# Two adjacency tiles loaded ahead of the first table's stores in a two-layer graph attention kernel

## The edit

The loads of tiles 0 and 1 (four halves) are issued right behind those of x, before any store. The loads of tiles 2 and 3 then stand behind the stores of groups 5, 7, 9 and 11, where all eight loads of tiles 0 to 3 stood behind the stores of the odd groups, 1 to 15. The sums and the packing of tiles 0 and 1 are done at groups 5, 7, 9 and 11 in place of 9, 11, 13 and 15. A wait in a branch for other inputs, which these inputs don't take, is added too.

```diff
+        FREE = 4
...
+            for t in range(2):
+                for h in range(2):
+                    load_half(t, t, h)
             for g in range(GROUPS):
                 store_h(g, g % 2)
-                if g % 2:
-                    load_half(g // 4, g // 4 % 2, g // 2 % 2)
+                if g > FREE and g % 2 and g < FREE + 8:
+                    load_half(g // 4 - FREE // 4 + 2, g // 4 % 2 ^ FREE // 4 % 2, g // 2 % 2)
...
-            FREE = 8
-
...
-            pairs(act, 4, FREE, both)
...
             for g in range(FREE, GROUPS):
                 both(g, g % 2)
-                if g % 2:
-                    add_half(g // 4 - FREE // 4, g // 4 % 2, g // 2 % 2)
+                if g % 2 and g < FREE + 8:
+                    add_half(g // 4 - FREE // 4, g // 4 % 2 ^ FREE // 4 % 2, g // 2 % 2)
...
-            FREE = 8
...
-            pairs(pe, 4, FREE, both)
             pe.wait_ge(planes_ready, 1)
             for g in range(FREE, GROUPS):
                 both(g, g % 2)
-                if g % 2:
-                    spread_bits(g // 4 - FREE // 4, g // 4 % 2, g // 2 % 2)
+                if g % 2 and g < FREE + 8:
+                    spread_bits(g // 4 - FREE // 4, g // 4 % 2 ^ FREE // 4 % 2, g // 2 % 2)
```

More of the change, by code:

```diff
@@ L365, in general_sync @@
         def general_sync(sp):
+            for k in range(4):
+                sp.wait_ge(l_gathered[k], 16 * LEFT * (EARLY + AHEAD) // 4)
             sp.wait_ge(g_dTc, 1)
```

## The computation

```python
h = maximum(layernorm(x), 0)
# layer 0: h W, logits leaky(e_src + e_dst) where adj > 0, softmax, times h W, elu
x = x + gat(h, adj, W, a)
h = maximum(layernorm(x), 0)
# layer 1: cosine of (h Wk.T) and (h Wq.T) where adj > 0, softmax, times h, mixed half and half with h
x = x + cos_gat(h, adj, Wq, Wk)
```

## Where the time went without the edit

| | |
|---|---|
| median of 3 runs | 1260.32 us (1257.61 to 1260.58) |
| profiled execution | 1256.95 us, span 1255.2 us |
| DVE, PE, ACT, POOL busy | 75%, 69%, 60%, 60% |
| HBM read, written | 316.08 MB, 12.85 MB |
| adjacency loads | 128 of 2,048 KB |
| stores of the first table | 16 of 264 KB, 4.1 us to landing |

### Its profile

How to read it: one execution, slowest core, us unless ns; L and a number is a source line. 1 busy time by engine, 2 the same in 40 slices (tenths; PEclk the granted TensorE clock), 3 DMA queues, 4 the chain that set the end, 5 groups by cost and what they waited for, 6 DMA issues and landing times.

```text
span 1255.2 us, 25203 instructions
## 1 busy us (share of the span) xinstructions
PE 860.5 (69%) x4120; PEld 582.2 (46%) x4120; DVE 938.3 (75%) x5837; ACT 759.1 (60%) x1249; POOL 748.7 (60%) x819
## 2 busy tenths in 40 slices
PE   3756777777877777768776777776235666677776
PEld 2533444444444444444444444444125566666665
DVE  6766778888888787878887878876334555599998
ACT  4768877888888787878787778873121111133331
POOL 4533445545454545454666566667777777777775
PEclk9777877878787778777778787876557767699998
DMA  7979999999999999999999999962222323333332
GB/s 237 328 249 365 419 394 391 364 387 365 372 378 361 357 369 358 372 379 364 377 370 376 360 370 383 384 256 48 54 51 59 65 64 65 63 71 71 70 72 58
DMA packets 68669, 329.39 MB, mean 262 GB/s; under 512 B 14994, under 2 KB 39956, under 8 KB 52244
## 3 DMA queue, kind: packets, MB, share of 16 engines
q1 hardware_dynamic: 48148, 285.69, 58.2%
q0 software_dynamic: 20480, 43.29, 15.0%
HBM read 316.08 MB, written 12.85 MB: 262 GB/s over the span
## 4 chain that ended last, share of the span: by engine, by line
POOL 31%; DMA 23%; issue 17%; DVE 16%; PE 10%; DVEq 2%; ACT 1%; POOLq 0%; SPq 0%; ACTq 0%
DMA G<-rows,gather_at 19%; POOL room L794 19%; POOL G L794 9%; PE bank L1018 4%; POOL rs L817 2%; DVE top L1181 2%; DMA rows<-stage 2%; DVE collect L1237 2%; DVE at L1184 1%; DMA room<-rows,edge_node 1%; PE bank L1073 1%; PE bank L1065 1%; PE bank L1108 1%; POOL invs L826 1%; PE bank L1101 1%
## 5 line engine op out<-in xcount | busy, mean ns | idle before, releaser
L910 ACT ACTIVATE summed_half<-room 128x4096 uint8<-128x4096 int32 x128 | 461.8, 3608 | 6.8 <-DVE edge_mid L1226 3.9
L794 POOL DMA_INDIRECT G<-rows,gather_at x320 | 310.0, 969 | 157.2 <-issue 84.7
L794 POOL DMA_INDIRECT room<-rows,edge_node x320 | 309.9, 968 | 94.1 <-issue 90.6
L1018 PE MATMUL bank<-room,planes 128*128 128x512 fp8e5 x1024 | 336.8, 485 | 0.0
L1018 PEld LDWEIGHTS bank<-room,planes 128*128 128x128 fp8e5 x1024 | 121.5, 119 | 196.4 <-issue 140.0
L1237 DVE TENSOR_SCALAR collect<-lane,edge_row,weight 128x128 f32<-128x128 f32 x640 | 177.1, 350 | 2.6 <-ACT weight L974 0.4
L892 ACT ACTIVATE away<-edge_mid,neg_mid 128x320 f32<-128x320 f32 x256 | 129.4, 553 | 81.7 <-DVE neg_mid L1332 74.5
L1101 PE MATMUL bank<-H,spread 128*128 (+1 forms) x640 | 108.4, 328 | 99.8 <-DVE spread L1230 99.8
L826 POOL TENSOR_TENSOR invs<-n2s,minus_half 128x2 f32<-128x2 f32 x64 | 52.4, 818 | 172.0 <-DVE n2s L1371 171.9
L974 ACT ACTIVATE weight<-logit 128x5 f32<-128x5 f32 x64 | 13.3, 208 | 230.3 <-DVE logit L1463 230.3
L1061 PE MATMUL bank<-count,tri 128*128 (+1 forms) x128 | 33.5, 332 | 169.5 <-DVE count L1310 169.5
(11 more groups left out here) (154 smaller groups left out, 1315.3 us busy)
## 6 DMA issues: line engine op xcount, KB each, us to landing
room<-in_adj SPq DMA_DIRECT2D x128, 2048.0 KB
G<-rows,gather_at POOLq DMA_INDIRECT x320
room<-rows,edge_node POOLq DMA_INDIRECT x320, 2.7
rows<-stage SPq DMA_DIRECT2D x16, 264.0 KB, 4.1
rows<-stage SPq DMA_DIRECT2D x64, 66.0 KB
out_rows<-hp SPq DMA_DIRECT2D x64, 64.0 KB
w0x<-in_w SPq DMA_DIRECT2D x1, 64.0 KB, 1.9
room<-in_wq SPq DMA_DIRECT2D x1, 64.0 KB, 2.1
```

The lines of the kernel that those rows point to most:

```text
L794: nc.gpsimd.indirect_dma_start(out=rows, out_offset=None, in_=table, in_offset=bass.IndirectOffsetOnAxis(ap=nodes, axis=0)).then_inc(lande ...
L910: nc.scalar.activation(summed_half[:], wide[:, par, h * HALF:(h + 1) * HALF], ACT.Copy, accum_out=entries[:, t, h:h + 1]).then_inc(halves_ ...
L1018: last = nc.tensor.matmul(words[par], planes[:, k], low_byte[:, par, k * WORDS:(k + 1) * WORDS], start=(k == 0), stop=(k == BITS - 1))
```

## Expected

The opening's latencies, then the first layer's adjacency stream at 420 GB/s, were taken to bound the kernel; a 16.5 us stall, less 2.27 us and under one microsecond, left about 13.5 us of delay: 1,273.5 us, range 1,265 to 1,280.

## Timing with the edit

The edit cost 1.1% of the run time.

The changed kernel takes 1272.57 us (median of 4 runs, 1271.85 to 1277.48) against 1258.96 us before (4 runs, 1255.45 to 1260.58): a ratio of 1.0114, 95% interval 1.0089 to 1.0139, or 13.6 us slower.

The account below looks back on a forecast made before the run.

Parts of the forecast that it names:

- the third staging waits for the first store: In the opening: first stores land at about 42 us, third staging stood at 25.38 us, so a stall of some 16.5 us.
- the queue serves in order: In the one queue of loads and stores: the first stores land only after 8.4 MB more, 20 us at 420 GB/s.
- the strongest way to a time that isn't slower: Stores don't wait behind the loads: the 2.27 us wait goes, the stream starts some 4 us earlier, for 1,256 us.
- the same work is left behind the stall: In the opening after the stall: only the half sums stand earlier; a pair of groups with a sum takes 9.3 us.
- 3 us off the stall: At the opening's end: the 2.27 us store wait mostly vanishes, under one microsecond is made ready, leaving about 13.5 us.
- the stream behind the opening gives none back: In the first layer's adjacency stream, bound by transfers: the delay of about 13.5 us stays whole.

## Review

### Why the prediction was right

The main cause: the 8.4 MB of adjacency loaded ahead of the first table's stores keep the first store from landing until 41 us, and ScalarE, which has only two staging buffers, waits 16.23 us for one of them. The whole opening stops with it, and the adjacency stream of the first layer, which begins when the opening ends, begins 16.7 us later (the load of tile 4 at 111.92 us against 95.23). The kernel takes 1272.57 us in place of 1258.96.

- The prediction said that the third staging waits for the first store, which lands at about 42 us, so that the opening stalls by some 16.5 us. That is right: the third staging stood at 41.18 us after 16.23 us of waiting, 15.8 us later than before. With only half of the bytes ahead (one tile), the wait there was 8.57 us and the loss 5.6 us; with a staging buffer for each group, which takes this wait away and leaves the loads ahead, the kernel took 1256.43 us against 1257.41 before (ratio 0.9984, interval 0.9962 to 1.0006). So the wait accounts for the whole loss within these intervals.
- It said that the queue serves in order. That is right for the queue, as the packets show: no table row moved from 24 to 30 us, and some 580 small packets went between 39 and 40 us. But it is not a condition of the loss, as I had made it when I named the strongest way to a time that isn't slower. With the first six stores in ScalarE's own queue ScalarE still waited 16.32 us, and the kernel took 1274.18 us (ratio 1.0118, interval 1.0074 to 1.0162): the queues took turns packet by packet, about 500 bytes of a store against 14,000 of a load.
- It said that the same work is left behind the stall, only with the sums earlier. The times bear this out: with the earlier sums alone, the loads put back, the kernel took 1256.47 us (ratio 0.9995, interval 0.9972 to 1.0018); with the loads alone moved, 1270.49 us (1.0109, interval 1.0063 to 1.0156).
- It took 3 us off the stall, since the old wait of 2.27 us for a store vanishes and a little is made ready in the stall, and so had 13.5 us left at the end of the opening. This term was mis-sized for the changed kernel. The old waits for stores, 2.7 us, did vanish, but from the third staging to the last took 54.86 us (41.18 to 96.04) against 55.04 before (25.38 to 80.42). The last two stagings, which now stand without sums between them, waited 1.05 and 3.08 us for TensorE, where the last staging of before waited 0.62 us; TensorE's granted clock was 0.59 from 86 to 97 us against 0.79 from 74 to 82 us before, and the eight projections of each of the last two groups took 2.10 us, where before only the last group but one did:

```profile
86.00:97.00 11.00, 8.02 (x39) 7.06 (x39) 4.78 (x21) 5.18 (x14) 6.28 (x13) 0.59 0.50 165
90.16 2.10 PE L1006 MATMUL bank<-w0x,room 128*128 128x130 f32 x8 [1.74 <-DVE room L1157]
93.90 2.10 PE L1006 MATMUL bank<-w0x,room 128*128 128x130 f32 x8 [0.78 <-DVE room L1157]
...
74.00:82.00 8.00, 6.80 (x38) 5.44 (x38) 2.92 (x13) 6.45 (x10) 3.99 (x11) 0.79 0.90 315
74.58 2.10 PE L1003 MATMUL bank<-w0x,room 128*128 128x130 f32 x8 [1.75 <-DVE room L1157]
79.33 1.05 PE L1003 MATMUL bank<-w0x,room 128*128 128x130 f32 x8
```

First come the lines of the changed kernel, then those of the kernel before. VectorE's closing work held the sum of tile 2 another 0.85 us longer (4.74 against 3.89). So the sum of tile 2 moved by 16.5 us, not 13.5. Where the last projections took 1.05 to 1.16 us, something was given back: 2.3 us with one tile ahead (third to last staging 52.76 us) and 1.6 us with the loads alone moved (53.46 us). Why TensorE had the lower clock at the end of the changed kernel's opening stays open.
- It said that the stream behind the opening gives none back. The profiled executions bear this out within a few us: the last sum was late by 20.1 us where the sum of tile 2 was late by 16.5, and in the same two places by 12.7 and 14.4 us with the loads alone moved, 18.6 and 16.9 with the first six stores in ScalarE's queue, and 9.0 and 6.4 with one tile ahead. The medians differ by 13.6 us, less than the opening of the one profiled execution lost; four executions of one kernel spread by 5 to 6 us, and 19 of the kernel before by 10.7.
- That the time came out within a microsecond of the 1,273.5 us forecast owes something to this spread: the stall was right, but the 3 us taken off it did not come off in the execution that was profiled. So the closeness is partly luck, and the mechanism is not.

The gain that one could look for, in the transfers that were partly idle at 20 to 25 us (187 GB/s before, 429 after), was not there to be had: with a staging buffer for each group, so with the waits gone and the loads ahead, tiles 0 to 3 are in the buffers early, but tile 4 still has to wait until the opening is over and frees a buffer (its load left at 92.90 us, against 95.23 before), and the time stays that of the kernel before.

### What to carry to other kernels

Before a large load is moved ahead of small stores, ask who waits for those stores: a pair of staging buffers turns a late store into a stall of the engine that stages, and here its length grew with the bytes ahead (8.4 MB made 16.2 us, 4.2 MB made 8.6). Loading earlier gains nothing where a later event frees the buffers that the stream needs; look for the first load that can't be moved. If a load must go first, give the stores' producer more buffers; a second queue did not help here.

### What the runs showed of the hardware

With the first six stores in ScalarE's queue, beside the loads in SyncE's, two hardware queues shared the transfer engines by packets, not by bytes: 177 packets of one against 176 of the other from 24 to 30 us, with 0.09 MB against 2.42 MB, and 28 ns for a row against 611 ns for a run of 16 KB. A store with rows of 528 bytes beside loads with rows of 16 KB thus got under 4% of the bytes, and took 21.5 us to land, as long as behind the loads in their own queue (21.7 us).

TensorE did nothing from 30 to 40 us in the changed kernel, and its granted clock was 0.50 from there to 50 us, the 1.2 GHz level: eight projections took 2.10 us at 45.84 us, where they had taken 1.13 us at 27.59 us. In the run with the loads ahead and the sums at their old groups the profile lists a clock of 1.00 all the way to 60 us, but eight projections took 2.10 us there at 24.26, 28.14 and 46.07 us, and 1.16 us only from 49.95 us on. So a clock of 1.00 at the start of a trace has to be checked against how long the same matmuls take. The wait at the third staging was as long in both (16.23 and 16.30 us), although the projections just before it took 1.13 us in the one and 2.10 us in the other, so TensorE's clock didn't make the stall.
